# Scores and P times V as plain float32 matmuls of 128 columns in a gated attention block

## The edit

Q, K, V and P stay whole float32 tiles. A head's scores are one float32 matmul of 128 columns, and so is its P times V, which reads the transposed P straight from `pT`. The splits of Q, K, P and V fall away on ScalarE, VectorE and GpSimd. The scores use two banks in turn, and so does P times V. Q and K have four places in SBUF, P's blocks two and V eight. The remainder of A is again one subtraction on VectorE. Waits follow, and the order of the last steps is changed.

```diff
-            unit_out = sb_a("unit_out", [P, 4, 2 * TH], F32R)
-
-
-        V_hi, V_lo = sb("V_hi", [P, 4, HU, DH], F32R), sb("V_lo", [P, 4, HU, DH], F32R)
+            unit_out = sb_a("unit_out", [P, 4, TH])
...
-        V_hi, V_lo = sb("V_hi", [P, 4, HU, DH], F32R), sb("V_lo", [P, 4, HU, DH], F32R)
+            unit_out = sb_a("unit_out", [P, 4, TH])
+
+
+        V = sb("V", [P, 8, HU, DH])
...
-        P_hl = sb("P_hl", [P, HU, 2, S], F32R)
-        small_a, a_rest = sb("small_a", [P, HU, S]), sb("a_rest", [P, HU, S])
+        hwT_hi, hwT_lo = (sb(n, [P, BH * S], F32R)[:, :] for n in ("hwT_hi", "hwT_lo"))
+        unused = sb("unused", [P, 2, D])
...
-        qk = sb("qk", [P, 2, HU, 2, 2 * S], F32R)
+        qk = sb("qk", [P, 4, HU, 2, S])
...
-        p_blocks, pT = sb("p_blocks", [P, Q32, HU, 32]), sb("pT", [P, 4, Q32, HU, 32])
+        p_blocks, pT = sb("p_blocks", [P, 2, Q32, HU, 32]), sb("pT", [P, 4, Q32, HU, 32])
...
+        def s_bank(u, b):
+            return heads(QP[:, :]) if isinstance(u, int) and u < EARLY else heads(flat(Sb)[:, b % 2 * D:b % 2 * D + D])
+
+        def a_bank(b):
+            return heads(flat(Ab)[:, b % 2 * D:b % 2 * D + D])
...
             def load_unit(g, b):
-                sp.dma_start(f32(qk[:, b % 2, :, :, :]).rearrange("p h a k -> p (h a) k"),
-                             qk_units[2 * g + b // BH, :, :, b % BH, :]).then_inc(ld_qk[b % 2], 16)
+                sp.dma_start(qk[:, b % 4, :, :, :].rearrange("p h a k -> p (h a k)"),
+                             qk_units[2 * g + b // BH, :, b % BH, :, :].rearrange("p c k -> p (c k)")).then_inc(
+                                 ld_qk[b % 4], 16)
...
             def first_units():
+
                 for i in range(4):
-                    sp.wait_ge(st[i], 16 * (G + 2))
+                    sp.wait_ge(st[i], 16 * (JOBS - 2))
+                store_blocks(0, 0)
                 sp.wait_ge(scores_done, 1)
-                load_unit(0, 2)
-                sp.wait_ge(scores_done, 2)
-                load_unit(0, 3)
-                store_blocks(0, 0)
+                load_unit(0, 4)
                 load_blocks(0, 0)
                 store_blocks(0, 1)
+                sp.wait_ge(scores_done, 2)
+                load_unit(0, 5)
+                load_blocks(0, 1)
+                store_blocks(0, 2)
                 sp.wait_ge(scores_done, 3)
-                load_unit(0, 4)
-                load_blocks(0, 1)
+                load_unit(0, 6)
+                load_blocks(0, 2)
                 sp.wait_ge(scores_done, 4)
-                load_unit(0, 5)
-                store_blocks(0, 2)
-                load_blocks(0, 2)
+                load_unit(0, 7)
...
-                    if not (last and b >= B - 2):
+                    if not (last and b >= B - 4):
                         sp.wait_ge(scores_done, B * g + b + 1)
-                        load_unit(g + (b + 2) // B, (b + 2) % B)
+                        load_unit(g + (b + 4) // B, (b + 4) % B)
...
-            def a_remainder(u, r):
-                reached(pool, a_lo_done, u)
-                pool.wait_ge(small_a_done, u + 1)
-                pool.wait_ge(a_hi_done, u + 1)
-                pool.tensor_tensor(a_rest[:, :, :], small_a[:, :, :], f32(A_hi[:, r, :, :]),
-                                   ALU.subtract).then_inc(a_rest_done, 1)
-
-            def probs_lo(u, r):
-                pool.wait_ge(p_hi_done, u + 1)
-                pool.tensor_tensor(blocked(P_hl[:, :, 1, :]), queries(pT[:, r, :, :, :]), f32(blocked(P_hl[:, :, 0, :])),
-                                   ALU.subtract).then_inc(p_lo_done, 1)
...
-            def unit_hi(i, n, src):
+            def unit(i, n, src):
                 reached(act, st[i], 16 * n)
-                high(unit_half(i, 0), by_batch(src), unit_hi_done[i])
-
-            def plain_unit_hi(i, n):
+                act.activation(unit_out[:, i, :], src, ACT.Copy).then_inc(unit_done[i], 1)
...
-                high(A_hi[:, r, :, :], Ab[:, :, 0, :], a_hi_done)
-
-            def small_attention(u):
-                reached(act, a_rest_done, u)
-                act.activation(small_a[:, :, :], Ab[:, :, 1, :], ACT.Copy).then_inc(small_a_done, 1)
...
-            def probs_hi(u, r, pairs):
-
-                act.wait_ge(pt_done[r % 2], 16 * Q32 * pairs)
-                reached(act, pv_done, u)
-                high(blocked(P_hl[:, :, 0, :]), queries(pT[:, r, :, :, :]), p_hi_done)
-
-            def v_evict_hi(u, b):
+            def v_evict(u, b):
                 act.wait_ge(v_done, u + 1)
-                reached(act, pv_done, u - 3)
-                high(V_hi[:, b % 4, :, :], heads(v_bank(u, b)), v_hi_done)
+                reached(act, pv_done, u - 7)
+                act.activation(V[:, b % 8, :, :], heads(v_bank(u, b)), ACT.Copy).then_inc(v_out, 1)
...
-            def unit_lo(i, n, src):
-                dve.wait_ge(unit_hi_done[i], n + 1)
-                low(unit_half(i, 1), by_batch(src), unit_half(i, 0), unit_lo_done[i])
...
-            def scores(u):
+            def scores(u, b):
                 reached(dve, exp_done, u)
                 dve.wait_ge(scores_done, u + 1)
                 dve.wait_ge(bm_done, u + 1)
-                dve.tensor_tensor(s_sb[:, :, :], Sb[:, :, 0, :], bm[:, :, :], ALU.add).then_inc(first_sum_done, 1)
-                dve.wait_ge(first_sum_done, u + 1)
-                dve.tensor_tensor(s_sb[:, :, :], Sb[:, :, 1, :], s_sb[:, :, :], ALU.add).then_inc(s_done, 1)
-                dve.wait_ge(s_done, u - EARLY + 1)
+                dve.tensor_tensor(s_sb[:, :, :], s_bank(u, b), bm[:, :, :], ALU.add).then_inc(s_done, 1)
+                dve.wait_ge(s_done, u + 1)
                 dve.tensor_reduce(negmax[:, :], s_sb[:, :, :], AX.X, ALU.max, negate=True).then_inc(max_done, 1)
 
-            def scores_early(u):
-                reached(dve, exp_done, u)
-                dve.wait_ge(scores_done, u + 1)
-                dve.wait_ge(bm_done, u + 1)
-                dve.tensor_tensor(s_sb[:, :, :], heads(QP[:, :]), bm[:, :, :], ALU.add).then_inc(first_sum_done, 1)
-                dve.wait_ge(first_sum_done, u + 1)
-                dve.tensor_reduce(negmax[:, :], s_sb[:, :, :], AX.X, ALU.max, negate=True).then_inc(max_done, 1)
-
             def attention_lo(u, r):
-                dve.wait_ge(a_rest_done, u + 1)
-                dve.tensor_tensor(A_lo[:, r, :, :], Ab[:, :, 0, :], a_rest[:, :, :], ALU.add).then_inc(a_lo_done, 1)
+                dve.wait_ge(a_hi_done, u + 1)
+                low(A_lo[:, r, :, :], a_bank(r), A_hi[:, r, :, :], a_lo_done)
...
-            def transpose_blocks(u):
+            def transpose_blocks(u, b):
                 dve.wait_ge(norm_done, u + 1)
-                reached(dve, rows_done, 16 * u)
-                reached(dve, p_lo_done, u - 3)
-                dve.transpose(p_blocks[:, :, :, :].rearrange("p j h r -> p h j r"),
+                reached(dve, rows_done, 16 * (u - 1))
+                reached(dve, pv_done, u - 3)
+                dve.transpose(p_blocks[:, b % 2, :, :, :].rearrange("p j h r -> p h j r"),
                               p_norm[:, :, :].rearrange("p h (j c) -> p h j c", j=Q32)).then_inc(blocks_done, 1)
-
-            def v_evict_lo(u, b):
-                dve.wait_ge(v_hi_done, u + 1)
-                low(V_lo[:, b % 4, :, :], heads(v_bank(u, b)), V_hi[:, b % 4, :, :], v_lo_done)
...
             def scores(u, g, b):
-                pe.wait_ge(ld_qk[b % 2], 16 * (B // 2 * g + b // 2 + 1))
-                reached(pe, s_done, u - EARLY)
-                if isinstance(u, int) and u == EARLY:
-                    pe.wait_ge(unit_lo_done[R21], JOBS)
+                pe.wait_ge(ld_qk[b % 4], 16 * (B // 4 * g + b // 4 + 1))
+                if not isinstance(u, int) or u >= 2 * EARLY or u == 1:
+
+                    pe.wait_ge(s_done, 1 if isinstance(u, int) and u == 1 else u - 1)
+                if isinstance(u, int) and EARLY <= u < 2 * EARLY:
+                    pe.wait_ge(unit_done[R21], JOBS + u - EARLY - 1)
                 for h in range(HU):
-                    K_hl, Q_hl = qk[:, b % 2, h, 0, :], qk[:, b % 2, h, 1, :]
-                    pe.matmul(Sb[:, h, :, :].rearrange("p a k -> p (a k)"), Q_hl[:, 0:S], K_hl,
-                              start=True, stop=False)
-                    last = pe.matmul(Sb[:, h, 0, :], Q_hl[:, S:2 * S], K_hl[:, 0:S], start=False, stop=True)
+                    last = pe.matmul(s_bank(u, b)[:, h, :], qk[:, b % 4, h, 1, :], qk[:, b % 4, h, 0, :],
+                                     start=True, stop=True)
                 last.then_inc(scores_done, 1)
 
-            def scores_early(u):
-
-                pe.wait_ge(ld_qk[u % 2], 16)
-                reached(pe, first_sum_done, u)
-                for h in range(HU):
-                    K_hl, Q_hl = qk[:, u % 2, h, 0, :], qk[:, u % 2, h, 1, :]
-                    pe.matmul(QP[:, tok(h)], Q_hl[:, S:2 * S], K_hl[:, 0:S], start=True, stop=False)
```

(196 more changed lines are left out.)

116 lines of the change are left out of this document (41 added, 75 removed).

## The computation

```python
def _L0_xattn_ref(hidden_states, key_value_states, attention_mask, position_bias, ln_weight, w_q, w_k, w_v, w_out):
    B, LQ, LK, D, H, DH = (2, 128, 128, 512, 32, 128)
...
    x = _rmsnorm(hidden_states, ln_weight)
    b, lq, _ = x.shape
    lk = key_value_states.shape[1]
    h_q = (x @ w_q.T).reshape(b, lq, H, DH)
    h_k = (key_value_states @ w_k.T).reshape(b, lk, H, DH)
    h_v = (key_value_states @ w_v.T).reshape(b, lk, H, DH)
    score = jnp.einsum('bqhd,bkhd->bhqk', h_q, h_k)
    score = score + position_bias[None]
    m = attention_mask[:, None]
    score = jnp.where(m, score, -jnp.inf)
    score = jax.nn.softmax(score, axis=-1)
    score = jnp.where(m, score, 0.0)
    attn = jnp.einsum('bhqk,bkhd->bqhd', score, h_v).reshape(b, lq, H * DH)
    out = attn @ w_out.T
    return hidden_states + out

def _L0_ffn_ref(x, base_W, base_b, router_W, router_b, A, B, expert_map):
...
    base_out = jnp.einsum('btd,od->bto', x, base_W) + base_b
    logits = jnp.einsum('btd,nd->btn', x, router_W) + router_b
    probs = jax.nn.softmax(logits, axis=-1)
    topk_p, topk_i = jax.lax.top_k(probs, E)
...
    h = jnp.einsum('btd,erd->bter', x, A)
    lora = jnp.einsum('bter,eor->bto', h * w[..., None], B) * SCALING
    return base_out + lora

x = x + jnp.tanh(g_xattn[0]) * _L0_xattn_ref(_layernorm(x, axis=-1), ctx_4096, mask_BxSxS2_bk0, ...)
x = x + jnp.tanh(g_ffn[0]) * _L0_ffn_ref(_layernorm(x, axis=-1), ...)
return x
```

## The kernel as it stood

| | before |
|---|---|
| measured, median of 3 | 866.93 us (864.89 to 867.2) |
| the profiled execution's own time, and its span | 868.73 us, 866.9 us |
| TensorE busy, matmuls | 837.8 us (97%), x4212 |
| weight loads | 708.9 us (82%), x4212 |
| VectorE busy | 639.1 us (74%) |
| ScalarE busy | 490.7 us (57%) |
| GpSimd busy | 510.3 us (59%) |
| DMA traffic | 214.73 MB, mean 248 GB/s |

### Its profile

One profiled execution on the slowest core, in us unless ns is written; L12 is line 12 of the kernel. 1 busy time (PEld: TensorE's weight loads), 2 busy tenths in 40 slices (PEclk: granted clock), 3 DMA queues, 4 the chain that ended last, 5 costly groups with the idle time before them and its releaser, 6 DMA issues.

```text
span 866.9 us, 14034 instructions
## 1 busy us (share of the span) xinstructions
PE 837.8 (97%) x4212; PEld 708.9 (82%) x4212; DVE 639.1 (74%) x1172; ACT 490.7 (57%) x1185; POOL 510.3 (59%) x352
## 2 busy tenths in 40 slices
PE   6999999999999998889999999999999999997898
PEld 5887888868888887778888888888888888886786
DVE  6888867886776657567777777777777777899574
ACT  5566676666776654545565555555555555555210
POOL 0354543554555542567777777777777777766522
PEclk9999999999999999899999999999999999999899
DMA  8876777769877797789898889898898898985001
GB/s 292 296 269 244 273 269 258 260 250 340 326 279 274 280 329 209 236 266 279 246 269 263 263 249 277 251 274 258 250 265 249 250 264 249 282 248 168 6 25 73
DMA packets 155393, 214.73 MB, mean 248 GB/s; under 512 B 10960, under 2 KB 109392, under 8 KB 154960
## 3 DMA queue, kind: packets, MB, share of 16 engines
q1 hardware_dynamic: 155344, 214.13, 76.2%
HBM read 128.11 MB, written 85.98 MB: 247 GB/s over the span
## 4 chain that ended last, share of the span: by engine, by line
PE 78%; DVE 10%; DMA 4%; issue 2%; ACT 2%; SPq 1%; POOL 1%; DVEq 0%; ACTq 0%; POOLq 0%
PE Sb L1433 4%; PE Sb L1435 4%; PE Ab L1604 4%; PE Sb L1434 4%; PE Sb L1580 4%; PE Vb L1424 4%; PE Ob L1424 4%; PE Ob L1425 4%; PE Ob L1426 4%; DMA p_rows<-p_blocks 4%; PE Vb L1426 3%; PE Vb L1425 3%; PE Kb L1424 3%; PE Kb L1426 3%; PE Kb L1425 3%; PE QP L1424 3%
## 5 line engine op out<-in xcount | busy, mean ns | idle before, releaser
L498 POOL TENSOR_TENSOR w_lo<-w_raw,w_hi 128x1280 fp32r<-128x1280 f32 (+1 forms) x29 | 84.8, 2923 | 122.0 <-ACT w_hi L648 122.0
L782 ACT ACTIVATE p_exp<-s_sb,negmax 128x128 f32<-128x128 f32 x256 | 99.8, 391 | 79.4 <-DVE negmax L1118 79.1
L542 POOL TENSOR_TENSOR a_rest<-small_a,A_hi 128x512 f32<-128x512 f32 x64 | 83.7, 1308 | 92.6 <-ACT small_a L776 92.6
L648 ACT ACTIVATE A_hi<-Ab 128x512 fp32r<-128x512 f32 x64 | 38.3, 598 | 131.2 <-PE Ab L1605 131.2
L535 POOL TENSOR_TENSOR bm<-bias,maskneg 128x512 f32<-128x512 f32 x64 | 83.4, 1303 | 22.8 <-DVE s_sb L1124 11.9
L547 POOL TENSOR_TENSOR P_hl<-pT,P_hl 128x512 fp32r<-128x512 f32 x64 | 83.6, 1306 | 2.4 <-ACT P_hl L648 2.4
L1114 DVE TENSOR_TENSOR s_sb<-Sb,bm 128x512 f32<-128x512 f32 x62 | 42.3, 682 | 56.9 <-PE Sb L1582 56.6
L648 ACT ACTIVATE U<-Sb 128x512 f32<-128x512 f32 x90 | 53.6, 600 | 41.3 <-PE Sb L1435 40.7
L1147 DVE STREAM_TRANSPOSE p_blocks<-p_norm 128x512 f32<-128x512 f32 x64 | 45.5, 712 | 42.3 <-DMA p_rows<-p_blocks 35.6
L1604 PE MATMUL Ab<-P_hl,V_hi 128*128 128x256 f32 x256 | 64.4, 329 | 11.3 <-POOL P_hl L547 6.9
L648 ACT ACTIVATE w_hi<-w_raw 128x512 fp32r<-128x512 f32 (+2 forms) x67 | 60.2, 903 | 22.7 <-PE Kb L1435 6.8
(11 more groups left out here) (300 smaller groups left out, 2708.5 us busy)
## 6 DMA issues: line engine op xcount, KB each, us to landing
qk_units<-unit_out SPq DMA_DIRECT2D x128, 512.0 KB, 3.3
qk<-qk_units SPq DMA_DIRECT2D x64, 1024.0 KB, 7.4
p_rows<-p_blocks SPq DMA_DIRECT2D x64, 256.0 KB, 3.8
pT<-p_rows SPq DMA_DIRECT2D x256, 64.0 KB, 3.9
w_raw<-wqk SPq DMA_DIRECT2D x31, 512.0 KB, 4.2
v_raw<-wv SPq DMA_DIRECT2D x32, 256.0 KB, 4.4
o_raw<-wo SPq DMA_DIRECT2D x32, 256.0 KB, 4.8
stage<-ctxT SPq DMA_DIRECT2D x8, 256.0 KB, 6.0
```

The lines of the kernel that those rows point to most:

```text
L498: pool.tensor_tensor(w_lo[:, n % 2, first:5, :], w_raw[:, n % 2, first:5, :], f32(w_hi[:, n % 2, first:5, :]), ALU.subtract).then_inc(w1_l ...
L542: pool.tensor_tensor(a_rest[:, :, :], small_a[:, :, :], f32(A_hi[:, r, :, :]), ALU.subtract).then_inc(a_rest_done, 1)
L648: act.activation(dst, src, ACT.Copy).then_inc(done, 1)
L782: last = act.activation(p_exp[:, i, :], s_sb[:, i, :], ACT.Exp, bias=negmax[:, i:i + 1], accum_out=rowsum[:, i:i + 1])
```

## On the chip

Change in run time: -3.3%.

The changed kernel takes 838.83 us (median of 4 runs, 837.85 to 839.27) against 866.65 us before: the ratio is 0.9674, with a 95% interval of 0.9652 to 0.9697. That is 28 us faster. The profiled execution of after took 837.85 us, its span is 836.1 us.

A forecast was written before the change was run, and what follows sets the result against it. The prediction took TensorE to bound the kernel where the change acts. From 867 us it added 3 us for dearer products and subtracted 9 us of vanished waits: 861 us, range 850 to 930.

The forecast's parts named there:

- TensorE bounds the kernel, so only what TensorE gains counts: Attention stretches from 420 to 740 us: TensorE busy all the time, so work taken from VectorE, GpSimd and ScalarE gains nothing.
- A product costs 0.23 us, so 3 us are lost: Scores and P times V: eight float32 products cost 1.84 us per unit against 1.79, some 3 us more over 64 units.
- The rival price of four times a transpose: Scores and P times V: 0.35 us per product, 65 us more in all, about 925 us; slower had chance 0.43.
- Of the waits of 11.4 us, 9 are gained; V's weights are waited for as before: Both ends of attention: TensorE's waits for low parts of P (6.9 us) and A (4.5) yield 9; V's weights' 2.3 stays.
- Halved traffic of Q and K buys nothing where TensorE never waits for it: Q and K's transfers: halving their bytes was claimed to gain nothing, as TensorE never waits for them.

## Afterwards

### Why the prediction was wrong

It said 861 us, in 850 to 930, and 0.48 for faster. The kernel takes 838.83 us. The direction was the likelier one of the forecast, the size was four or five times too small.

**The main cause.** TensorE stood still less. The work and the traffic around it fell away, and with them its waits at the start of the attention part, in its last units and in the projections, and behind the waits of the attention part the stretches at a lower clock (0.73 granted from 350 to 360 us before, 1.00 after). With the work, the few places and the doubled bytes of before put back into the changed kernel, it took 864.74 us, ratio 0.9977 to before, although its products were the new ones. Put back one after another, on top of each other: the attention part's split work 8.3 us (847.13), the single banks and few places 5.2 (852.28), the split of Q and K 3.0 (855.32; alone it costs 6.3), the doubled bytes 9.4 (864.74). The price of the products is the smaller cause: the kernel before with only its products made plain float32 matmuls took 861.38 us, 6.3 us less. The single sizes are good to 3 or 4 us by their intervals, and depend on the order in which they are put back; their sum, 26 and 6 us, is 4 us more than the gain.

**"TensorE bounds the kernel, so only what TensorE gains counts."** True from 420 to 740 us, where it was busy for all of the time before and after, and a unit (one batch and four heads) went from 7.32 to 7.24 us. It failed for the projections: they were left out, and gave 7.7 us. Six short waits behind the first loads, 3.2 us in all and 1.2 us at most, stood there; with VectorE's subtractions for Q and K put back into the changed kernel five of them came back, and it took 845.13 us, 6.3 us more. Up to 2 us of the 7.7 may be chance.

**"A product costs 0.23 us, so 3 us are lost."** The term was mis-sized, and with it its sign: a product costs 1.70 / 8 = 0.2125 us, under the 0.224 us at which it breaks even, and 64 units gain 5 us. A margin of 3% on a price cannot carry a sign when the price is guessed from a neighbour. The trace shows each product as two matmuls with a weight load each, and each lasts 275 ns where one of 128 columns in fp32r lasted 222: 53 ns more, about what 128 more columns cost among the fp32r matmuls, (389 - 222) / 3 = 56 ns by those of 512 columns. The Trainium skill says, in "FP8 and Floating Point Precision", section "TensorE Precision Notes", that true float32 takes four passes through the array. By that rule a product is an estimated 0.23 us, the spacing of fp32r matmuls of 4 x 128 columns, and the trace agrees within a tenth with its 0.21. The rival price of four times a transpose, 0.35 us, did not come: a transpose, 0.088 us and a single matmul in the trace, is no measure for a product. (With its 65 us for 64 units that rival comes to 867 + 65 - 9 = 923 us, not quite its 925.)

**"Of the waits of 11.4 us, 9 are gained; V's weights are waited for as before."** Right in kind and too small. The wait for the low part of P (6.9 us) and nearly all for the low part of A, the attention's output (4.5), went, and so did 2.3 us for V's weights and 2.4 us for the scores' single bank, which the sum did not have. It left out what a wait drags behind it, too: after two of them 13 matmuls ran 0.43 us apart instead of 0.23, and a unit's scores and P times V took nearly twice as long, 4.3 us in all.

**"Halved traffic of Q and K buys nothing where TensorE never waits for it."** This step failed outright, and was the dearest: with all else put back, the doubled bytes (and two buffers moved in SBUF to make room for them) made the kernel 9 us slower (ratio 0.9868 to 0.9977), all of it between the third unit's scores and the last's, 451.3 against 442.1 us. TensorE waited 0.5 us for Q and K in that run. It waited for the low part of A, which VectorE made late because VectorE stood waiting for P: a store of P landed after 4.1 us instead of 2.1, and VectorE waited 46.3 us for them instead of 17.2. In the kernel before this wait is 35.6 us, and 0.6 us in the changed kernel, where P's blocks have two places; it stands in the page of before, and that was the hint, with the DMA engines busy for 0.99 and 0.97 of the windows from 360 to 380 us. So the cost is shown with a single place for P's blocks. What the bytes would cost in the changed kernel with nothing else put back was not tried.

### What to carry to other kernels

When an engine is busy for 97% of the span, look for the missing 3% by timeline and not by share: work, places and bytes around it decide there, and a wait can also cost a slow stretch behind it. Ask of each transfer what else rides in its queue, above all where a chain of dependent steps passes through HBM, and look at what the other engines wait for: TensorE waited for VectorE, and VectorE for a store. And where a new price lies within a few per cent of break-even, run the operation alone before its sign enters a sum.

### What the runs showed of the hardware that was not expected

A float32 matmul of 128 x 128 by 128 columns cost TensorE 0.82 / 4 = 0.205 us among the scores and 0.88 / 4 = 0.22 us in P times V. There the moving operand is read in four blocks of 32, but that is not why: with the products changed in the kernel before, where its 128 columns lie side by side, P times V took 0.89 us. Why it is dearer than the scores stays open. In place of a product the kernel before had two fp32r matmuls, of 256 and 128 columns, in 0.92 / 4 = 0.23 us among the scores and 0.87 / 4 = 0.22 us in P times V. So at this width the exact product was cheaper in the scores, no dearer to speak of in P times V, and it needed no split.
